# Graph attention in three layers: Y built one layer ahead with a power-of-two scale per partition, rescaled in place at the turn of the layer, program unrolled

## The diff under test

Y of the next layer is built during the current one.

In layers 0 and 1, as soon as four tiles of the next layer's Wh and v are known, their own maximum per partition is rounded to a power of two (`q_of`), and Y of that group is built with that shift while the current layer goes on: product on GpSimd, high and middle part on ScalarE, residue on VectorE, low part on GpSimd. This is done for the first 5 groups (EARLY); the last 3 share one shift and are built in the first block of their own layer, with the product on VectorE. At the turn the common shift Q is known, and each group of Y is multiplied in place by a power of two (`rescale`, two VectorE operations a group). Layer 0's first 5 groups are built among the conversions of the prologue. Y of layer 1 lies in a second buffer and in the staging area of `adj`; U shrinks to a ring of two rows.

Besides, the addition of the share to X moves from ScalarE and GpSimd to one VectorE operation that reads PSUM (`take`); the sum of Wh is taken as the sum of h (accumulated by ScalarE's copy) times W, and no more as a sum on GpSimd; ScalarE makes 4, 3 and 3 of the 4 sign tiles in a layer's first block, where it made 3, 2 and 2; u is fetched one block ahead; and all block loops are written out. The diff is cut to its core; longer runs of removed lines stand in the kernel above.

```diff
...
@@ -53,14 +54,21 @@
 QUARTERS = 4
 ALPHA = (0.01, 0.2, 0.2)
 SLOTS = (4, 8, 8)
-SHIFT = 60.0
+SHIFT = 86.0
+LN2 = math.log(2.0)
+MAGIC = 1.5 * 2.0 ** 23
 EPS = 1e-5
 MIX = 0.2
 BIT = (0x20, 0x10)
-FIRST_TILES = (3, 2, 2)
+FIRST_TILES = (4, 3, 3)
 ACT_TILES = (4, 3, 3)
+EARLY = 5
+QC = EARLY + 1
+URING = 2
+Q_AT, EXP_AT, PRODUCT_AT, HIGH_AT, REST_AT, MID_AT, LOW_AT = 5, 7, 1, 2, 4, 5, 7
+TAKE_AT = 3
@@ -71,9 +79,8 @@
 ELU_AT = 6
 POOL_STEPS = (4, 8, 11)
 POOL_AT = (3, 4, 5)
-TAKE_AT = 7
 PE_LAST = (0, 1, 5, 6)
-ACT_TURN_AT, ACT_PROJ_AT, ACT_FETCH_AT = 1, 3, 5
+ACT_TURN_AT, ACT_PROJ_AT, ACT_FETCH_AT = 1, 3, 4
...
+        def y_tiles(layer, t0, t1):
+            if layer != 1:
+                return Y[:, t0:t1, :]
+            if t1 <= T // 2:
+                return Yodd[:, t0:t1, :]
+            size = PARTS * E1
+            at = 8 * 2 * GW
+            return room[:, at:at + T // 2 * size].bitcast(BF16).rearrange("p (t c) -> p t c", t=T // 2)[:, t0 - T // 2:t1 - T // 2, :]
...
+        def blocks(body):
+            for pair in range(NB // 2):
                 body(pair, 0)
                 body(pair, 1)
-            if peel_last:
-                body(NB // 2 - 1, 0)
-                body(NB // 2 - 1, 1)
         def slot_of(layer, pair, u, g):
...
@@ -413,7 +429,11 @@
                     if first and u:
                         pe.wait_ge(mean_ready, layer + 1)
                     if not first:
-                        pe.wait_ge(share_ready, share_no(layer, pair, u) - 1)
+                        pe.wait_ge(x_added, share_no(layer, pair, u) - 1)
+                        if layer < 2:
+                            pe.wait_ge(wh_ready, epi(layer, pair, u) - 1)
+                    elif layer:
+                        pe.wait_ge(x_added, shares(layer - 1, *LAST, u))
                     def products(g, which_i):
                         s = slot_of(layer, pair, u, g)
...
                             if g == 4:
-                                pe.wait_ge(wh_summed, epi(layer, 0, 0))
-                                for i in range(BT):
-                                    last = pe.matmul(bank(1, 2)[:, 0:E1], ones[:, :], whsum[:, i, :], start=(i == 0), stop=(i == BT - 1))
-                                last.then_inc(mean_psum, 1)
+                                pe.wait_ge(sum_ready, layer + 1)
+                                pe.matmul(bank(1, 2)[:, 0:C], hwide[:, :], rhs[:, layer, 0:C], start=True, stop=True).then_inc(mean_psum, 1)
                             pe.wait_ge(y_ready, layer * NG + g + 1)
...
+            def low(layer, m):
+                pool.wait_ge(y_mid, layer * NG + m + 1)
+                pool.tensor_tensor(parts(layer, m, 2), yf[:, m % 2, :, :, :], parts(layer, m, 1), ALU.subtract).then_inc(y_built, 1)
+            for m in range(EARLY):
+                low(0, m)
...
+                def product(m, layer=layer):
+                    n = (layer + 1) * NG + m
+                    pool.wait_ge(y_built, n - 1)
+                    pool.wait_ge(bd_ready, (layer + 1) * QC + m + 1)
+                    t = slice(m * GT, (m + 1) * GT)
                     for k in range(2):
-                        last = pool.tensor_tensor(yf[:, g % 2, :, k, :], Wh[:, t, :], wide(bd[:, k, t], E1), ALU.mult)
+                        last = pool.tensor_tensor(yf[:, m % 2, :, k, :], Wh[:, t, :], wide(bd[:, k, t], E1), ALU.mult)
...
-                        product(g + 2)
+                    if EARLY <= g + 3 < NG:
+                        low(layer, g + 3)
                     if layer == 0:
                         join(0, g)
-                if layer < 2:
-                    pool.wait_ge(mean_psum, layer + 1)
-                    clear_sum(layer + 1)
                 def add(pair, u, layer=layer):
                     first = isinstance(pair, int) and pair == 0
                     for g in range(NG):
-                        if g == TAKE_AT and not first:
-                            take(pair - 1, u)
+                        m = 2 * pair + u - 3
+                        if layer < 2 and m >= 0 and g == PRODUCT_AT:
+                            product(m)
+                        if layer < 2 and m >= 0 and g == LOW_AT:
+                            low(layer + 1, m)
...
-                               ACT.Relu if layer <= 0 else ACT.Copy).then_inc(hT_ready, 1)
+                               ACT.Relu if layer <= 0 else ACT.Copy,
+                               accum_out=hsum[:, (layer + 1) % 2, at:at + 1] if layer < 2 else None).then_inc(hT_ready, 1)
...
+            def fetch(n):
+                layer, b = divmod(n, NB)
+                if layer:
+                    act.wait_ge(u_stored[b % 2], urow_count(layer - 1, b // 2))
+                elif b:
+                    act.wait_ge(u_rest_stored, 16)
+                else:
+                    act.wait_ge(u_first_stored, 16)
+                act.dma_start(U[:, n % URING, :], u_rows[b:b + 1, :, :].rearrange("o t p -> o (t p)").broadcast_to([P, BW])
+                              ).then_inc(u_in[n % URING], 16)
+            def exps(layer, col, m0, m1):
+                act.wait_ge(q_ready, layer * QC + col + 1)
+                t = slice(m0 * GT, m1 * GT)
+                act.activation(bd[:, 0, t], vu[:, t, 0], ACT.Exp, bias=qln[:, 0, col:col + 1])
+                act.activation(bd[:, 1, t], vu[:, t, 0], ACT.Exp, bias=qln[:, 1, col:col + 1], scale=ALPHA[layer]).then_inc(bd_ready, 1)
+            def high(layer, m):
+                act.wait_ge(y_product, layer * NG + m + 1)
+                if layer == 1 and m == NG // 2:
+                    act.wait_ge(stage_read, NB * NG)
+                act.copy(parts(layer, m, 0), yf[:, m % 2, :, :, :]).then_inc(y_high, 1)
+            def mid(layer, m):
+                act.wait_ge(y_rest, layer * NG + m + 1)
+                act.copy(parts(layer, m, 1), yf[:, m % 2, :, :, :]).then_inc(y_mid, 1)
...
-                    act.wait_ge(u_first_stored, 16)
-                    act.dma_start(U[:, 0:BW], u_line[:, 0:BW].broadcast_to([P, BW])).then_inc(u_first_in, 16)
+                    fetch(0)
+                if 0 <= b - 2 < EARLY:
+                    exps(0, b - 2, b - 2, b - 1)
+                if 0 <= b - 3 < EARLY:
+                    high(0, b - 3)
+                if 0 <= b - 4 < EARLY:
+                    mid(0, b - 4)
...
+                exps(layer, EARLY, EARLY, NG)
                 def signs_of(pair, u, layer=layer):
...
+                    first = pair == 0
+                    b = 2 * pair + u
+                    at = layer * NB + b
+                    m = b - 3
+                    if b:
+                        act.wait_ge(u_in[at % URING], 16 * (at // URING + 1))
                     for g in range(NG):
...
+                        if b == 0 and EARLY < g + 3 <= NG:
+                            mid(layer, g + 2)
+                        if b == 0 and EARLY <= g + 3 < NG:
+                            high(layer, g + 3)
+                        if not (b == 0 and g == 0):
                             group_signs(pair, u, g)
...
+                        if b == 0 and g == 0:
+                            act.wait_ge(exps_in, layer + 1)
+                            act.activation(ac[:, :, :], ac[:, :, :], ACT.Exp).then_inc(ac_ready, 1)
+                        if g == ACT_FETCH_AT and at + 1 < LAYERS * NB:
+                            fetch(at + 1)
+                        if layer < 2 and b >= 2 and g == EXP_AT and b - 2 < EARLY:
+                            exps(layer + 1, b - 2, b - 2, b - 1)
+                        if layer < 2 and m >= 0 and g == HIGH_AT:
+                            high(layer + 1, m)
+                        if layer < 2 and m >= 0 and g == MID_AT:
+                            mid(layer + 1, m)
+                        if layer and g == ELU_AT and b:
                             elu(*before(pair, u))
                         if g == ACT_TURN_AT and not first:
                             turn_out(layer, pair - 1, u)
                         if g == ACT_PROJ_AT and not first:
                             project_out(layer, pair - 1, u)
-                        if g == ACT_FETCH_AT and not first and layer < 2:
-                            fetch(layer, pair - 1, u)
...
+            def q_of(layer, col, m0, m1):
+                alpha = ALPHA[layer]
+                dve.wait_ge(vu_ready, m1 if layer == 0 else epi(layer - 1, *LAST, 1) + 1 if m1 == NG else epi(layer - 1, 0, 0) + m1)
+                link(dve.reduce_max(vmax[:, :], vu[:, m0 * GT:m1 * GT, 0], AX.X))
+                dve.tensor_scalar(q[:, 0, col:col + 1], vmax[:, :], 1.0 / LN2, MAGIC, ALU.mult, ALU.add)
+                link(dve.tensor_scalar(q[:, 1, col:col + 1], vmax[:, :], alpha / LN2, MAGIC, ALU.mult, ALU.add))
+                dve.tensor_scalar(qln[:, :, col:col + 1], q[:, :, col:col + 1], MAGIC, -LN2, ALU.subtract, ALU.mult).then_inc(q_ready, 1)
+            def product(layer, m):
+                n = layer * NG + m
```

(139 more changed lines are left out.)

139 lines of the change are left out of this document (32 added, 107 removed).

## What the kernel has to compute

```
h = relu(layernorm(x))                     # before layer 0, and again after it
Wh = h @ W                                  # 4096 x 64
e = leaky_relu(u + v.T + c)                 # u, v: one number per node
att = softmax(where(adj > 0, e, -huge), axis=1)
layer 0:    x = x + att @ Wh + bias
layers 1,2: h = 0.2 * h0 + 0.8 * elu(att @ Wh)
x = x + concat(h0, h1, h2) @ mlp_w + mlp_b
```

## Baseline

| quantity | before |
|---|---|
| time, median of 3 | 768.63 us |
| span of the profiled execution | 765.9 us |
| PE busy | 627.2 us (82%) |
| VectorE (DVE) busy | 624.2 us (81%) |
| ScalarE (ACT) busy | 456.3 us (60%) |
| GpSimd (POOL) busy | 246.2 us (32%) |
| DMA | 76.58 MB, 100 GB/s over the span |
| chain that ended last, by engine | PE 47%, DVE 20%, issue 11% |

### One profiled run, no edit

How to read it: one execution, slowest core, us unless ns; L and a number is a source line. 1 busy time by engine, 2 the same in 40 slices (tenths; PEclk the granted TensorE clock), 3 DMA queues, 4 the chain that set the end, 5 groups by cost and what they waited for, 6 DMA issues and landing times.

```text
span 765.9 us, 17633 instructions
## 1 busy us (share of the span) xinstructions
PE 627.2 (82%) x6579; PEld 593.3 (77%) x6579; DVE 624.2 (81%) x1064; ACT 456.3 (60%) x807; POOL 246.2 (32%) x236
## 2 busy tenths in 40 slices
PE   3936689779688778467999999989378999999985
PEld 2826578678678667356899999988278999999975
DVE  6789999999999995499967788774699779777782
ACT  2344696777577671157657866762358866767630
POOL 2958715745555555267000000001362000000000
PEclk9997999999999999779999999999699999999998
DMA  7998689879989700000000000000000000000000
GB/s 281 202 269 237 240 320 261 309 221 359 306 184 397 180 5 11 1 28 2 1 15 3 15 14 14 15 2 15 1 28 1 9 2 9 7 7 8 8 2 14
DMA packets 27320, 76.58 MB, mean 100 GB/s; under 512 B 15008, under 2 KB 16256, under 8 KB 18944
## 3 DMA queue, kind: packets, MB, share of 16 engines
q1 hardware_dynamic: 12096, 69.46, 29.0%
q10 hardware_dynamic: 15168, 6.34, 3.7%
HBM read 74.70 MB, written 1.10 MB: 99 GB/s over the span
## 4 chain that ended last, share of the span: by engine, by line
PE 47%; DVE 20%; issue 11%; POOL 3%; DMA 3%; ACT 1%; DVEq 1%; POOLq 0%; ACTq 0%; SPq 0%
PE ps L425 43%; DVE room L1005 4%; DVE room L985 4%; DVE signs L842 3%; PE ps L392 3%; DVE yf L979 2%; DVE S L894 2%; DMA u_rows_dram<-vu 1%; DMA room<-adj_dram 1%; PE ps L379 1%; ACT signs L689 1%; DVE S L899 1%; POOL S L568 1%; POOL mask L529 1%; DVE num L914 1%
## 5 line engine op out<-in xcount | busy, mean ns | idle before, releaser
L425 PE MATMUL ps<-Y,room 128*128 128x195 bf16 x6144 | 559.9, 251 | 95.9 <-DVE room L985 66.0
L425 PEld LDWEIGHTS ps<-Y,room 128*128 128x128 fp8e4 x6144 | 533.7, 99 | 116.4 <-issue 92.2
L689 ACT ACTIVATE signs<-U,vc 128x512 int8 (+1 forms) x616 | 386.9, 709 | 63.3 <-DMA u_rows_dram<-vu 37.2
L1005 DVE SCALAR_TENSOR_TENSOR room<-mask,signs 128x512 uint32<-128x512 uint32 x192 | 151.3, 788 | 24.5 <-ACT signs L689 13.1
L985 DVE SCALAR_TENSOR_TENSOR room<-mask,room 128x512 uint32<-128x512 uint32 x192 | 144.2, 751 | 0.8
L894 DVE TENSOR_REDUCE S<-ps 128x260 f32<-128x780 f32 (+1 forms) x54 | 44.8, 871 | 69.4 <-PE ps L425 69.4
L842 DVE TENSOR_SCALAR signs<-U,nvc 128x512 uint8 (+1 forms) x152 | 89.5, 597 | 0.0
L495 POOL TENSOR_TENSOR whsum<-whsum,Wh 128x260 f32<-128x260 f32 (+1 forms) x26 | 24.4, 940 | 183.3 <-ACT Wh L642 182.3
L601 POOL TENSOR_TENSOR X<-X,yf 128x256 f32 (+2 forms) x27 | 19.8, 734 | 176.0 <-ACT yf L649 175.2
L626 ACT ACTIVATE hT<-ps 64x512 f32<-64x512 f32 (+1 forms) x27 | 14.7, 543 | 92.9 <-PE ps L379 92.9
L529 POOL TENSOR_TENSOR mask<-mask,oddbits 128x512 uint32 (+1 forms) x32 | 49.9, 1559 | 35.7 <-DVE room L985 35.7
(11 more groups left out here) (88 smaller groups left out, 322.8 us busy)
## 6 DMA issues: line engine op xcount, KB each, us to landing
room<-adj_dram SPq DMA_DIRECT2D x64, 1024.0 KB, 8.3
U<-u_rows_dram ACTq DMA_DIRECT2D x17, 256.0 KB, 4.7
U<-u_rows_dram ACTq DMA_DIRECT2D x1, 1792.0 KB, 8.9
X<-x_dram SPq DMA_DIRECT2D x4, 256.0 KB, 3.5
out_dram<-X SPq DMA_DIRECT2D x7, 128.0 KB, 1.9
u_rows_dram<-vu ACTq DMA_DIRECT2D x17, 2.0 KB, 8.1
out_dram<-X SPq DMA_DIRECT2D x2, 64.0 KB, 1.6
rhs<-w_dram SPq DMA_DIRECT2D x1, 48.0 KB, 3.7
```

The lines of the kernel that those rows point to most:

```text
L425: last = pe.matmul(bank(u, i)[:, k * PARTS * E1:(k + 1) * PARTS * E1], weights(s, which, jj, i), yhat(j, k), start=(j == 0 and k == 0), st ...
L689: last = act.activation(s8[:, jj * BW:(jj + 1) * BW], urow(pair, u), ACT.Sign, bias=vc[:, j:j + 1])
L1005: dve.scalar_tensor_tensor(out=slot(s, 0), in0=edges(pair, g), scalar=bit, in1=signs[:, g % TSLOTS, :], op0=ALU.bitwise_and, op1=ALU.bitwi ...
```

## On the chip

| | before | after |
|---|---|---|
| time, median | 768.2 us (4 runs, 767.75 to 768.64) | 905.06 us (4 runs, 904.46 to 905.65) |
| span of the profiled execution | 765.9 us | 903.5 us |
| PE busy | 627.2 us | 660.1 us |
| slices of 40 in which the clock granted to PE has the digit 9 | 35 | 16 |

The account below looks back on a forecast made before the run. It took matmuls waiting for Y to bound each layer's first row block, and VectorE to bound layer 0. Turns 14 plus start and branches 5 minus layer 0's 11 gave 8 us less: 760 us, range 745 to 776.

Parts of the forecast that it names:

- the cost of the addition: Layer 0: VectorE takes over the sum into X, about 0.4 us a block, in five or six blocks it bounds.
- The turn of the layer: First row block of a layer: groups and the chain before them get shorter, 7 us gained per turn, 14 for two.
- The early start: Chain before a layer's first matmul: product, high, residue, middle and low become one multiply, 3.5 us gained per turn.
- the multiply in place: Turn of a layer: two in-place multiplies of 128x780 per group on VectorE, each at most about 0.5 us.
- the time of a group: A layer's first block: a group falls from 4.34 to some 3.1 us; groups 5 to 7 still build Y, some 2 us each.
- VectorE's added work: Layer 0, five or six VectorE-bound blocks: sum into X, a residue and four small operations make it 11 us later.
- the strongest way to the other side: Layer 0: stretched VectorE operations and in-order waits coupling four engines, 3.5 us a block for seven blocks, 779 us; slower had 0.26.
- the start of layer 0 and the loop branches: Start of layer 0 and the loop branches: together they may give 5 us.

## Review

### Why the prediction was wrong

The prediction was 760 us, a gain of 8; the kernel took 905.06 us, 137 more than before.

**The main cause is the place of the addition to X in VectorE's order.** PE may start a block (512 rows, 8 groups of matmuls) only when the share of the block two before it, which goes into X, has been read from the PSUM banks that it is about to fill. Before, ScalarE copied that share out; the change gives it to VectorE, in group 3 of the block, behind steps of the epilogue (the row factors and the division of the block in front) that begin only when PE has ended that block. So the addition, 0.4 us of work, ties the start of PE's block to 6.6 us of VectorE work that starts at the end of PE's last one; in layer 2 PE stood still from 732.1 to 738.7, and the period of a block rose from 23.5 to 32.3 us. The trace has 18 such waits, six in each layer: 64.4 us in layer 0, 39.8 us in each of the others, 144.0 in all. With the addition moved to group 1 and nothing else the kernel took 804.67 us, 100.4 less; with it in group 2, 862.41; and a signal at the same place in the kernel before, with no work moved, took it from 768.2 to 870.9 us. These runs show it from both sides.

**What the pause costs beyond itself.** In layer 2 a pause of 6.6 us made the block 8.8 us longer. Behind each of its six pauses the granted clock was 0.50 (1.2 GHz) for the first 2.8 us, with 18 matmuls, and 0.51 to 0.99 (0.76 in the mean) for the next 2.8 us. By these clocks 1.4 + 0.7 = 2.1 us are lost, an estimate that fits the 2.2 us between 8.8 and 6.6. That a wait can leave TensorE at the lower clock when it resumes, and that a loop then pays this on every turn, is what the Trainium skill, "TensorE: Matmul & The Clock Gate", tells in its section "HAM oscillation — how this bites in real kernels", there of waits for DMA; the trace agrees, for waits on another engine.

**The step that failed: the cost of the addition.** The prediction priced it as "about 0.4 us a block", VectorE time in layer 0, and said that layer 1 hides the same work behind PE. The size of the operation was right (0.41 us); the step was wrong in that it counted busy time and did not ask who waits for the operation, and behind what it stands. The diff shows PE's wait on the addition ahead of a block and the place in group 3; the kernel starts the epilogue in group 2. Layers 1 and 2 lost more than layer 0 did, 48 us each against 42, though VectorE had slack there. A stretch of layer 1 before (length; busy PE, PEld, DVE, ACT, POOL; clock, DMA share, GB/s) has it busy 101 of 140 us:

```profile
400.00:540.00 140.00, 133.89 (x1507) 130.43 (x1505) 101.11 (x208) 88.44 (x161) 9.58 (x14) 1.00 0.07 12
```

**The turn of the layer: forecast 7 us each, measured 0.** From the last matmuls of layer 1 to the end of layer 2's first block it was 48.1 us, against 48.4 before. The early start was there (PE began 3.2 us earlier behind the layer's end, 3.5 were forecast), and the multiply in place took 0.42 us of VectorE, within the 0.5 assumed. The forecast read the trace before as if the next block began at 583.22; what begins there is the last group of the first block, whose first group began at 553.43, but the 7 us are not worked out from that. What failed is the time of a group. ScalarE made middle part, high part and three sign tiles of a group in this order; the parts wait for VectorE's residue and product, and VectorE's masks for the signs. That closed a ring: from start to start, residue 0.7, middle part 0.5, high part 0.5, signs 2.1, first mask 0.6, VectorE's sign tile 0.4, second mask 0.6 and product 0.7 us, together the 6.1 us a group that the chain shows, against 4.34 before and the 3.1 (and 2 more in three groups) of the prediction, which looked at VectorE's share alone. With the signs made first, on top of the addition in group 1, the time fell by another 16.9 us, to 787.76, the first block of layer 2 ended 42.3 us behind the end of layer 1, and layers 1 and 2 by then were 3.0 and 6.4 us shorter than in the kernel before: the gain forecast at the turn does exist, at 3 to 6 us a layer instead of 7 a turn.

**Layer 0: the forecast was 11 us for VectorE's added work.** The mechanism that the prediction named as the strongest way to the other side, in-order waits that couple four engines in layer 0, does occur: ScalarE waited, in one block of the run with the addition in group 1, 6.6 us with the high part of the next Y for GpSimd's product; the copy of the projection stood behind it, then the addition to X, then PE, which waited 7.7 us. With the high part put behind that copy (residue and middle part one group later) on top of the two other orders, the time fell by 19.6 us to 768.12, beside 768.92 us for the kernel before. But the prediction gave it 3.5 us a block in layer 0 alone, 779 us at the worst, and did not see that the main tie lay in all three layers. Of the 42 us that layer 0 lost, 9 came back with the addition, 4 with the signs and 16.5 with the high part. With the three orders mended layer 0 is 12.5 us longer than before, which is near the 11 forecast; whether this rest is VectorE's added work was not tried by itself.

**Nothing for the written-out program.** It stays in the runs that took 804.67, 787.76 and 768.12 us, and the loops stay in the one that took 870.9; so it does not explain the loss. Whether it gains or costs a few microseconds by itself was not tried, and the 5 us that the prediction gave the start of layer 0 and the loop branches are shown by no run.

So 905.06 us is made of three orders, taken away one upon the other: 100.4, 16.9 and 19.6 us, together 136.9. What is left is the sum of the prediction in small: about 10 us gained in layers 1 and 2, 12.5 lost in layer 0, and a time equal to that before (ratio 0.9988, 0.9975 to 1.0002).

### What to carry to other kernels

When an operation moves to another engine, its price is not its length but what stands in front of it in that engine's order and who waits behind it: if the waiter is the engine that bounds the stage, and a step ahead of the operation waits for that same engine, the two run in turns. Look for such rings in the order of each engine, with every wait written beside it, before summing busy time; a slack of 28% on an engine did not help. It can be enough to move the operation ahead of the step that blocks: one constant gave back 100 us here.

### What the runs showed of the hardware beyond that

A pause of PE of 6.6 us cost 8.8 us a block, with a granted clock behind it of 0.50 for 2.8 us and of 0.51 to 0.99 for the next 2.8 us: how long the lower clock lasts differs from pause to pause of the same length. VectorE's multiply of 128x780 bf16 in place by a value per partition took 0.42 us.
